# Three more empty steps ahead of the expert tiles of batches 5 and 6, the last batch's tail in them, an earlier copy of k, and scatters in thirds

### Which function is being tuned?

```python
h = layernorm(x) * (1 + ca) + sa
x = x + ga * attention(h)          # q, k rotated and masked with decay, norm per head, silu(g) *, @ o_w
h = layernorm(x) * (1 + cb) + sb
logits = h @ gate_w.T
mult, sel = sparse_mixer_top2(logits)      # two experts for a token, with their weights
h1 = einsum('th,eih->eti', h, w1); h3 = einsum('th,eih->eti', h, w3)
y = einsum('eti,ehi->eth', silu(h1) * h3, w2)
x = x + gb * einsum('eth,te->th', y, dense_w)
```

### What was edited?

Three more step numbers stay empty ahead of tile 61 (steps 64 to 66), so that tile 61 enters at TAIL_STEP + 10 and all later tiles three steps later. The logits and ranks of batch 7 move by one step, the combines by three (that of batch 5 by six). ScalarE copies the transposed k after three of the four head copies instead of after all four. GpSimd issues the first twelve of the sixteen scatters of group 3 as 6, 3 and 3 behind the gates of tiles 0, 1 and 2 of batch 7, where it issued 8 behind tile 0 and 4 behind tile 2. The last gathers and the last scatter are written out; their order stays.

```diff
-ENTRY = [k + (3 if k >= FIRST_TILE[1] else 0) for k in range(NT)]
+ENTRY = [k + (3 if k >= FIRST_TILE[1] else 0) + (3 if k >= FIRST_TILE[3] else 0) for k in range(NT)]
 LAG, WEIGHTS, ACTS = 3, 6, 3
 STEPS = ENTRY[-1] + 4
-COMBINED_AT = {2: 14, 3: 20, 4: 32, 5: 41}
+COMBINED_AT = {2: 17, 3: 23, 4: 35, 5: 47}
...
-        GATED_AT, TAIL_AT, LOGITS_AT, RANK_AT = 5, 8, 8, 11
+        GATED_AT, TAIL_AT, LOGITS_AT, RANK_AT = 5, 8, 9, 12
...
                 for h in range(HG):
+                    if h == 3:
+                        copy_k(i)
                     last = act.activation(q_heads[:, h, :], qT[:], ACT.Copy, scale=table("own")[:, h:h + 1])
...
                 part_heads(i)
-                copy_k(i)
...
                 gate_tile(i, 1)
+                for move, *which in after_tile1:
+                    move(*which)
...
-            attention(7, 6, after_gates=((gather, 1, 0, 8),), after_tile0=((scatter, 3, 0, 8),), after_tile2=((scatter, 3, 8, 12),))
+            attention(7, 6, after_gates=((gather, 1, 0, 8),), after_tile0=((scatter, 3, 0, 6),), after_tile1=((scatter, 3, 6, 9),), after_tile2=((scatter, 3, 9, 12),))
...
-            for g in (2, 3):
-                gather(g, 0, TOP * T)
-            scatter(LAST, 0, TOP * T)
-            for g in range(4, B - 1):
-                gather(g, 0, TOP * T)
+            gather(2, 0, 8)
+            gather(3, 0, 8)
+            scatter(4, 0, 8)
+            gather(4, 0, 8)
+            gather(5, 0, 8)
+            gather(6, 0, 8)
```

More of the change, by code:

```diff
@@ L1636, in gather_ready, with attention @@
                 pool.sem_inc(gather_go, 1)
-            def attention(i, b, after_gates=(), after_tile0=(), after_tile2=()):
+            def attention(i, b, after_gates=(), after_tile0=(), after_tile1=(), after_tile2=()):
                 if b is not None:
```

### What did one profiled run look like?

How to read it: one execution, slowest core, us unless ns; L and a number is a source line. 1 busy time by engine, 2 the same in 40 slices (tenths; PEclk the granted TensorE clock), 3 DMA queues, 4 the chain that set the end, 5 groups by cost and what they waited for, 6 DMA issues and landing times.

```text
span 540.5 us, 12173 instructions
## 1 busy us (share of the span) xinstructions
PE 486.7 (90%) x3859; PEld 360.9 (67%) x3859; DVE 326.6 (60%) x1077; ACT 232.1 (43%) x632; POOL 279.0 (52%) x252
## 2 busy tenths in 40 slices
PE   4999899889998999899989998999899976998973
PEld 2467565655785677566856786678567776898973
DVE  4655777457745875657658845755677631743543
ACT  2313521462356324522573367437543453555530
POOL 2126416832352266588522854725456885574562
PEclk9999999999999999999999999999999997999988
DMA  6260034313122141132331432533324175799942
GB/s 211 90 226 1 2 144 147 85 55 139 40 84 80 59 129 44 36 83 76 99 103 59 141 98 67 148 112 102 96 66 120 51 225 145 231 318 289 281 111 58
DMA packets 55788, 62.83 MB, mean 116 GB/s; under 512 B 4976, under 2 KB 38896, under 8 KB 55600
## 3 DMA queue, kind: packets, MB, share of 16 engines
q1 hardware_dynamic: 51760, 53.86, 32.4%
q0 software_dynamic: 3968, 8.20, 5.1%
HBM read 42.61 MB, written 19.43 MB: 115 GB/s over the span
## 4 chain that ended last, share of the span: by engine, by line
PE 64%; POOL 11%; issue 7%; DVE 6%; DMA 6%; ACT 5%; SPq 0%; POOLq 0%; DVEq 0%; ACTq 0%
PE bank L561 12%; PE bank L688 10%; PE bank L520 6%; PE bank L591 5%; PE bank L700 5%; POOL rows L1601 5%; PE bank L736 4%; PE bank L585 4%; PE bank L544 3%; POOL y_back L1623 3%; PE bank L606 3%; PE bank L622 2%; ACT q_heads L898 2%; POOL head_rstd L1585 2%; PE bank L599 2%
## 5 line engine op out<-in xcount | busy, mean ns | idle before, releaser
L1585 POOL TENSOR_TENSOR head_rstd<-head_var,minus_half 128x16 f32<-128x16 f32 x32 | 96.4, 3011 | 116.4 <-DVE head_var L1184 116.0
L688 PE MATMUL bank<-xT,w_sb 128*128 128x128 f32 x792 | 107.3, 279 | 4.3 <-DVE act_sb L1353 3.2
L1173 DVE TENSOR_TENSOR probs<-bank,tab 128x512 f32<-128x512 f32 x128 | 82.4, 685 | 39.4 <-PE bank L591 21.1
L688 PEld LDWEIGHTS bank<-xT,w_sb 128*128 128x128 f32 x792 | 99.7, 197 | 7.6 <-issue 5.5
L1353 DVE TENSOR_TENSOR act_sb<-silu_h,bank 128x256 f32<-128x256 f32 x99 | 41.2, 417 | 72.8 <-PE bank L700 42.4
L561 PE MATMUL bank<-q_heads,kT 32*128 32x512 f32 x256 | 83.8, 638 | 0.8 <-ACT k_rows L912 0.3
L1623 POOL DMA_INDIRECT y_back<-results,dest x60 | 57.7, 962 | 39.3 <-DMA results<-y_rows 21.7
L1601 POOL DMA_INDIRECT rows<-h_rows,dest x64 | 63.4, 990 | 27.2 <-issue 19.6
L988 ACT ACTIVATE silu_h<-bank 128x256 f32<-128x256 f32 x99 | 38.1, 385 | 59.3 <-PE bank L688 59.3
L700 PE MATMUL bank<-w_sb,act_sb 128*128 x396 | 62.0, 280 | 0.8 <-issue 0.8
L736 PEld LDWEIGHTS bank<-tab 128*128 128x128 f32 x268 | 35.8, 192 | 28.9 <-issue 21.7
(11 more groups left out here) (163 smaller groups left out, 772.9 us busy)
## 6 DMA issues: line engine op xcount, KB each, us to landing
w_sb<-in_w SPq DMA_DIRECT2D x99, 256.0 KB, 3.1
tile_rows<-rows SPq DMA_DIRECT2D x15, 325.0 KB, 4.5
rows<-y_back SPq DMA_DIRECT2D x3, 1495.0 KB, 6.4
results<-y_rows SPq DMA_DIRECT2D x14, 320.0 KB, 3.7
x_sb<-in_x SPq DMA_DIRECT2D x8, 256.0 KB
rows<-y_back SPq DMA_DIRECT2D x2, 975.0 KB, 6.0
out<-x SPq DMA_DIRECT2D x7, 256.0 KB
tile_rows<-rows SPq DMA_DIRECT2D x6, 260.0 KB, 3.7
```

Source lines behind the costliest of these rows:

```text
L688: last = pe.matmul(h_bank[k % 2][:, n * P:(n + 1) * P], w13_sb[:, k % WEIGHTS, n * P:(n + 1) * P], xT[:, k % 2, :], start=True, stop=True)
L1173: dve.tensor_tensor(probs[:, g * HG:(g + 1) * HG, :], bank(i, f"score{t}{g}")[:].rearrange("p (h m) -> p h m", h=HG), causal.unsqueeze(1). ...
L1585: pool.tensor_tensor(head_rstd[:], head_var[:, t % 2], minus_half[:], ALU.pow).then_inc(pool_norm_step, 1)
```

### What were the times without the change?

| | before |
|---|---|
| median of three runs | 542.61 us |
| the profiled execution, its own time | 542.25 us |
| its span in the trace | 540.5 us |
| granted TensorE clock, mean | 0.987 |
| PE busy | 486.7 us (90%) |
| DVE busy | 326.6 us (60%) |
| POOL busy | 279.0 us (52%) |
| ACT busy | 232.1 us (43%) |

### Faster or slower?

The edit saved 1.1% of the run time.

| | before | after |
|---|---|---|
| median | 541.89 us (541.04 to 544.5, 4 runs) | 536.8 us (536.37 to 537.77, 4 runs) |
| ratio, 95% interval | | 0.9891 (0.9856 to 0.9926) |
| span in the trace | 540.5 us | 535.3 us |
| granted TensorE clock, mean | 0.987 | 0.979 |

The kernel became 5.1 us faster by the medians and 1.1%, or 5.9 us, by the ratio. The forecast had 532.8 us, so a little over half of the expected 10 us came. The profiled execution of after took 537.14 us. PE was busy for 488.3 us (486.7 before), and the mean clock is lower than before.

A forecast was written before the change was run, and what follows sets the result against it. TensorE, 90% busy and in program order, was taken as the bound. Gains of 4.5 (filled wait), 1 (clock), 1 (scatter), 2.5 (k copy) and 1 (stores) sum to 10 us: 532.8 us, range 527 to 539.5.

The forecast's parts named there:

- the wait at tile 61: TensorE's 6.6 us wait for tile 61's rows takes in work needing none of them: about 5.5 us, minus about 1 for refilling.
- a shorter hole: Behind the wait for tile 61, TensorE's clock, at 0.77 for 10 us, partly recovers: 1 us more gained.
- a scatter less: One scatter fewer (0.97 us and its gap) ahead of batch 7's last gate tile: rows about 1 us sooner.
- the k copy: Copying k a head earlier cuts the value products' 7.6 us wait; half the saving over eight batches counted, 2.5 us.
- earlier stores and gathers: Tile 60's results are stored earlier, so gathers start earlier and block VectorE's combines less: 1 us.
- The named danger: Slower if batch 5's combine, three steps from the end, holds up VectorE and the last gather; one condition for about 546 us.

### Why was the prediction half right?

The main cause of the measured outcome is that two parts each made the kernel faster, but within the whole change the second brought less than half of what was forecast for it. The attention part ends 3.6 us sooner in the mean of the traces (436.2 for 439.7), about what the earlier k copy and the scatters were forecast to bring. The tail from there on became only 1.8 us shorter (93.6 for 95.4), where 6.5 had been forecast, because the work moved into TensorE's wait was itself what tile 61 then waited for, and because it ran at half clock. By itself, the earlier k copy with the scatters in thirds gave 0.9932 of the time before (0.9909 to 0.9954, about 3.7 us), the three empty steps by themselves 0.9919 (0.9895 to 0.9943, about 4.4 us); the whole change gave 0.9891 (0.9856 to 0.9926, about 5.9 us). The forecast time of 532.8 us lies 9.8 us below the 542.61 of before, where its sum has 10.

How much of it is the clock was tried with spare matmuls, whose results nobody uses, put into TensorE's short waits to hold the clock up. In the changed kernel they gave 0.9821 of the time before (0.9767 to 0.9875), a gain of 9.7 us or 3.8 more than without them; the intervals overlap a little. In the kernel before they gave 2.2 us (0.996, 0.9931 to 0.9989), so the clock cost something there already. With the clock held up in both, the change is worth about 7.5 us, not 10, an estimate from the two gains. By the same estimate the clock takes 1.6 us more in the changed kernel than in the one before, where the forecast had 1 us less. How the missing 4 us divide between the clock and the rest is open within the noise of these runs.

- **That the wait at tile 61, the first tile that needs rows of batches 5 and 6, would be filled by work that needs none of its rows, for 5.5 us, less 1 for refilling the pipeline.** The mechanism was right, the size was not. The longest wait for the rows fell from 6.6 to 0.7 us. But counted from the end of attention (batch 7's last output projection), tile 61's hidden product began only 1.6 us sooner (14.4 us for 16.0), and batch 2's combine 2.3 us sooner. The work counted was not all free: batch 7's norm comes off GpSimd behind the last scatters, TensorE waits 2.2 us for it, and logits, transposes back and ScalarE's two copies of 0.59 us then stand in a row ahead of tile 61's own copy. Two of the pieces were also counted at half clock (a hidden product at 1.71 us and an output product at 0.85, where they take 0.89 and 0.45 at full clock). Even with the clock held up in both kernels the steps brought 1.6 us at tile 61, 3.0 at batch 2's combine (24.6 for 27.5) and 2.6 at the end (89.1 for 91.7).
- **That a shorter hole gives back 1 us of the clock.** This step failed. The hole was cut into pieces of 2.2 and 1.4 us with sparse work around them, and the granted clock fell all the same, to 0.50, for 10.2 us where it had been 6.8. The moved work lay inside: the logits took 1.87 us instead of 0.96 with the clock up. It fell once more, for 3.4 us, behind a new 3.65 us stall; before, it had fallen a second time as well, for 3.4 us behind a 3.0 us stall near the end. With the holes filled it stayed at 1.00 around tile 61 and tile 61's hidden product came 1.8 us sooner. The Trainium skill, "TensorE: Matmul & The Clock Gate", section "What's actually happening", names two states of the gate that one will see, half and full rate; the stretches agree, 0.50 or 1.00 in every microsecond around tile 61 in which the clock did not change. The same page's "Terms" put the penalty at the throttled time times one minus the ratio; by that the 13.6 us of 10.2 and 3.4 cost 6.8 us, and the 10.2 us of the kernel before 5.1, estimates and upper bounds here, as TensorE was not busy in all of it. The runs with the holes filled measured 3.8 and 2.2 us.
- **That a scatter less ahead of batch 7's last gate brings the rows 1 us sooner.** Mis-sized: 0.2 us. The rows are complete only after all sixteen scatters, and a scatter taken from behind the third gate tile stands behind the second. From the first to the last of them GpSimd took 30.65 us before and 30.42 in the changed kernel. The rows came sooner because the attention part ahead of the scatters did.
- **That the k copy is worth half of what it could save, 2.5 us.** Mis-sized, a little on the low side. The waits of the value products for it fell by 3.1 us (7.6 to 4.5), and the first of those scatters, which comes behind the last k copy, is issued 3.0 us sooner (408.70 for 411.73). Nothing later swallowed it.
- **That earlier stores and gathers block VectorE less, for 1 us.** Wrong in sign at batch 3's combine: its wait rose from 0.76 to 3.73 us. TensorE had come closer to it, while the store that its gathers need stood in SyncE's queue behind weight loads that wait for tile 62, and was issued 20.0 us after the end of attention for 20.1. With that store moved ahead of the loads the wait vanished, and the time was 536.1 us for 536.8, which is undecided.
- **The named danger, batch 5's combine three steps from the end.** It did not make the kernel slower. The later place took a 3.0 us stall away and added no other on TensorE. But it put 256 KB of output 0.44 us ahead of the last results' store, which then took 4.3 us instead of 2.1. With the combine put back by three steps a stall of 3.25 us returned and the time was not told apart (0.9883 of before, against 0.9891): TensorE finished 2.7 us later, counted from the end of attention (90.1 for 87.4), and the kernel ended no later, since the end of the changed kernel waits for the last results' store and the gathers behind it instead.

### What carries over to other kernels?

Work that is moved into a wait is not free when the clock level falls with the wait: price it at the level of the stretch it moves into, and look whether short waits around it bring the clock down. Spare matmuls in the remaining holes are a cheap test of it; make it in the kernel before as well, since only the difference belongs to the change. Before counting a wait as room for other work, follow what that work waits for itself, for a chain of norm, logits and copies put ahead of a tile becomes the tile's new wait. And when TensorE gets ahead in one place, look for queues whose order was set for the old pace, such as a store behind loads that wait for later tiles. Splitting a queue's work differently ahead of a point does not bring its last item sooner when the queue has no idle time in it.

### What did the runs show of the hardware?

- The clock fell in the changed kernel with no wait over 2.2 us near it: TensorE was busy for 1.04 of the 2 us from 440 and for 0.71 of the 2 us from 442, and the level dropped at about 444.5 us. In one run of the kernel with the empty steps alone it did not drop, after waits of 1.8 and 1.5 us. The mean clock varies from run to run of that kernel, and the time with it: 535.0 and 535.3 us at 0.991 and 0.994, against 537.9 to 540.5 at 0.979 to 0.987. Only the 535.0 us run has a trace, so that the other eight lost their clock around tile 61 is likely, not shown.
- With sixteen spare float32 matmuls of 128 by 128 in the changed kernel's short waits the clock stayed at 1.00 from 440 to 460 us. In that trace they delayed nothing that could be seen: the second transpose of tile rows behind the transposes back came 2.2 us after them, as it did without spare matmuls in the run whose clock never fell there.
- A store of 192 KB took 4.3 us from issue to landing right behind another store of 256 KB, and 2.1 us when issued 3.8 us after it. It varies, though: with 0.44 or 0.45 us between the two it took 3.5 us in the run of the empty steps alone and 3.1 us in the changed kernel with its holes filled.
